# The first expert of a mixture-of-experts loop in another order

## The diff under test

The second bias of blocks 0 to 2 is made right after the first two up blocks, and that of the others between later products. `combine` of the last two groups moves, and writes to another bank. The output products, multiplies, roundings and low parts of the first two halves follow one list, `EARLY` (half, chunk): chunks 0 and 1 of both halves, then chunk 2 of both; the last two stand among the up products of the second expert's first half.

```diff
-        LN_BANK, TOKEN_BANK, COMB_BANK = 4, 5, 2
+        LN_BANK, TOKEN_BANK = 4, 5
+        def comb_bank(g):
+            return norm_bank(GROUPS - 1) if g >= GROUPS - 2 else 2
...
-        COMBINED = {(0, 1): GROUPS - 2, (1, 1): GROUPS - 1}
+        EARLY = [(0, 0), (0, 1), (1, 0), (1, 1), (0, 2), (1, 2)]
...
+            def second_biases(t):
+                s, n = blocks[t]
+                pe.wait_ge(r_s["ct"], max(-(-(s + n) // GN), GROUPS - 2))
+                pe.matmul(ps[:, t, 0:n], b2_sb[:, :], combT[:, s:s + n], start=True, stop=False, skip_group_check=True)
+            def early_down(k):
+                n, c = EARLY[k]
+                for t in range(2 * c, 2 * c + 2):
+                    down(k - c, t, (0, n), n)
...
-            for j in range(2):
-                for t in range(NB):
-                    up(j * NB, t, (0, j), j or t >= 2)
-                    if (j, t) in COMBINED:
-                        combine(COMBINED[j, t])
-            pe.wait_ge(r_s["ct"], GROUPS)
-            for t, (s, n) in enumerate(blocks):
-                mm = pe.matmul(ps[:, t, 0:n], b2_sb[:, :], combT[:, s:s + n], start=True, stop=False, skip_group_check=True)
-            mm.then_inc(r_s["b2"], 1)
-            for t in range(NB):
-                down(0, t, (0, 0), 0)
-            for n in range(2, 5):
+            for t in range(2):
+                up(0, t, (0, 0), False)
+            for t in range(3):
+                second_biases(t)
+            up(0, 2, (0, 0), True)
+            pe.wait_ge(r_s["sub"], GROUPS)
+            combine(GROUPS - 2)
+            up(0, 3, (0, 0), True)
+            second_biases(3)
+            for t in range(4, NB):
+                up(0, t, (0, 0), True)
+            for t in range(2):
+                up(NB, t, (0, 1), True)
+            combine(GROUPS - 1)
+            early_down(0)
+            for t in range(2, 4):
+                up(NB, t, (0, 1), True)
+            early_down(1)
+            second_biases(4)
+            for t in range(4, NB):
+                up(NB, t, (0, 1), True)
+            second_biases(5)
+            early_down(2)
+            early_down(3)
+            pe.wait_ge(w_split, 2)
+            for c in range(NG):
+                for t in range(2 * c, 2 * c + 2):
+                    up(2 * NB, t, (1, 0), True)
+                if c < 2:
+                    early_down(4 + c)
+            for n in range(3, 5):
                 step(n, n % 4)
...
-            for n in range(2):
-                for t in range(NB):
-                    gelu(n, t, n, n)
-                    if (n, t) in COMBINED:
-                        combine(COMBINED[n, t])
+            def early_high(k):
+                n, c = EARLY[k]
+                high(k, c, n, False)
+            for t in range(3):
+                gelu(0, t, 0, 0)
+            combine(GROUPS - 2)
+            gelu(0, 3, 0, 0)
+            early_high(0)
+            for t in range(4, NB):
+                gelu(0, t, 0, 0)
+            early_high(1)
+            for t in range(2):
+                gelu(1, t, 1, 1)
+            combine(GROUPS - 1)
+            for t in range(2, 4):
+                gelu(1, t, 1, 1)
+            early_high(2)
+            for t in range(4, NB):
+                gelu(1, t, 1, 1)
+            early_high(3)
+            act.wait_ge(b1_ready, 2)
             for c in range(NG):
-                high(c, c, 0, False)
-            for c in range(NG - 1):
-                high(NG + c, c, 1, False)
-            step(2, 0, False, False)
-            step(3, 1, False, False)
+                act.wait_ge(lo_done, EARLY.index((0, c)) + 1)
+                for t in range(2 * c, 2 * c + 2):
+                    gelu(2, t, 0, 2)
+                if c < 2:
+                    early_high(4 + c)
+                if c:
+                    high(2 * NG + c - 1, c - 1, 0, True)
+            act.wait_ge(down_done, EARLY.index((0, 2)) + 1)
+            step(3, 1)
...
-            for n in range(4):
-                step(n, n, None, n == 0, n // 2)
+            for k, (n, c) in enumerate(EARLY):
+                mul(k, c, n, 0, None, n == 0, 2 * (n * NG + c) + 2)
+                if k == 1:
+                    hidden_biases(1, 1)
+                if k:
+                    n, c = EARLY[k - 1]
+                    low(k - 1, c, n)
+            for n in range(2, 4):
+                step(n, n, None, n // 2)
```

More of the change, by code:

```diff
@@ L660, in combine @@
                 for k, at_col in enumerate(rt_cols):
-                    mm = pe.transpose(ps[0:E, COMB_BANK, at_col:at_col + P], comb[:, (g * RT + k) * E:(g * RT + k + 1) * E],
+                    mm = pe.transpose(ps[0:E, comb_bank(g), at_col:at_col + P], comb[:, (g * RT + k) * E:(g * RT + k + 1) * E],
                                       ident[:, :])
@@ L875, in combine @@
                 act.wait_ge(r_s["t"], g + 1)
-                act.activation(combT[:, g * GN:(g + 1) * GN], ps[0:E, COMB_BANK, 0:GN], ACT.Copy).then_inc(r_s["ct"], 1)
+                act.activation(combT[:, g * GN:(g + 1) * GN], ps[0:E, comb_bank(g), 0:GN], ACT.Copy).then_inc(r_s["ct"], 1)
             def probabilities(g):
@@ L997, in high, with step @@
                 act.activation(g_hi[:, gs, s:s + n], gbuf[:, gs, s:s + n], ACT.Copy).then_inc(hi_done, 1)
-            def step(n, gs, first, early, q=None):
+            def step(n, gs, q=None):
                 b = n if q is None else q
                 if b % 2 == 0:
-                    act.wait_ge(b1_ready, n // 2 + 1 if q is None else 2 * i + q // 2 + 1)
+                    act.wait_ge(b1_ready, 2 * i + q // 2 + 1)
                 for c in range(NG):
-                    if not early:
-                        act.wait_ge(lo_done, (n - 2) * NG + c + 1)
+                    act.wait_ge(lo_done, (n - 2) * NG + c + 1)
                     gelu(n, 2 * c, gs, b)
@@ L1008, in step @@
                     if c == 0:
-                        if not first:
-                            high(n * NG - 1, NG - 1, 1 - gs, b >= 3 or q is not None)
+                        high(n * NG - 1, NG - 1, 1 - gs, True)
                     else:
-                        high(n * NG + c - 1, c - 1, gs, not early)
+                        high(n * NG + c - 1, c - 1, gs, True)
             act.wait_ge(b1_ready, 1)
-            for n in range(2):
-                for t in range(NB):
-                    gelu(n, t, n, n)
-                    if (n, t) in COMBINED:
-                        combine(COMBINED[n, t])
-            for c in range(NG):
-                high(c, c, 0, False)
-            for c in range(NG - 1):
-                high(NG + c, c, 1, False)
-            step(2, 0, False, False)
-            step(3, 1, False, False)
+            def early_high(k):
[19 more added lines that the diff above has]
+            act.wait_ge(b1_ready, 2)
+            for c in range(NG):
+                act.wait_ge(lo_done, EARLY.index((0, c)) + 1)
[7 more added lines that the diff above has]
+            step(3, 1)
             with act.Fori(1, HALVES // 4) as i:
                 for q in range(4):
-                    step(4 * i + q, q % 2, False, False, q)
+                    step(4 * i + q, q % 2, q)
             high(HALVES * NG - 1, NG - 1, 1, True)
@@ L1219, in _, with mul @@
                 route(Z, q)
-            def mul(m, c, gs, cs, loaded, first):
+            def mul(m, c, gs, cs, loaded, first, gelus=None):
                 s, n = chunks[c]
@@ L1227, in mul @@
                     dve.wait_ge(c_loaded[cs], loaded)
-                dve.wait_ge(gelu_done, 2 * m + 2)
+                dve.wait_ge(gelu_done, 2 * m + 2 if gelus is None else gelus)
                 dve.tensor_tensor(gbuf[:, gs, s:s + n], gbuf[:, gs, s:s + n], cbuf[:, cs, s:s + n],
@@ L1237, in low, with step @@
                                   ALU.subtract).then_inc(lo_done, 1)
-            def step(n, q, loaded, first, e=None):
+            def step(n, q, loaded, e=None):
                 for c in range(NG):
@@ L1246, in step @@
                         low(n * NG + c - 1, c - 1, q % 2)
-                    elif not first:
+                    else:
                         low(n * NG - 1, NG - 1, 1 - q % 2)
-            for n in range(4):
-                step(n, n, None, n == 0, n // 2)
+            for k, (n, c) in enumerate(EARLY):
[7 more added lines that the diff above has]
+                step(n, n, None, n // 2)
             with dve.Fori(1, HALVES // 4 - 1) as i:
                 for q in range(4):
-                    step(4 * i + q, q, 16 * i, False, 2 * i + q // 2)
+                    step(4 * i + q, q, 16 * i, 2 * i + q // 2)
             for q in range(4):
                 n = HALVES - 4 + q
-                step(n, q, 16 * (n // 4), False, n // 2 if q < 2 else None)
+                step(n, q, 16 * (n // 4), n // 2 if q < 2 else None)
             low(HALVES * NG - 1, NG - 1, 1)
```

## The program it belongs to

```python
h = jax.nn.gelu(jnp.einsum('td,edh->teh', xt, w1) + b1, approximate=False)
y = jnp.einsum('teh,ehd->ted', h, w2) + b2
out = jnp.einsum('ted,te->td', y, comb)
```

## Where the time went without the edit

| | |
|---|---|
| time, median of 3 runs | 1301.58 us (1301.45 to 1304.19) |
| profiled execution: time, span | 1302.34 us, 1300.6 us |
| TensorE busy | 1258.7 us, 97% of the span |
| VectorE busy | 1105.6 us, 85% |
| ScalarE busy | 955.5 us, 73% |
| GpSimd busy | 329.2 us, 25% |
| granted TensorE clock, mean | 0.979 |

### Profiler output for the unedited kernel

The page is one execution under the profiler, slowest core; times in us unless marked ns, Lnnn a source line. Parts: engine busy times, 40 slices in busy tenths (PEclk is TensorE's granted clock), DMA queues, the critical chain, the costliest instruction groups (busy, mean ns, idle before and its releaser), DMA issues.

```text
span 1300.6 us, 21744 instructions
## 1 busy us (share of the span) xinstructions
PE 1258.7 (97%) x6828; PEld 1042.2 (80%) x6828; DVE 1105.6 (85%) x1350; ACT 955.5 (73%) x1453; POOL 329.2 (25%) x290
## 2 busy tenths in 40 slices
PE   6999996699999999999999999999999999999998
PEld 6888884468888888888888888888888888888886
DVE  3457775479999999999999999999999999999997
ACT  3456654368887888878888778888788887888876
POOL 2334443212222222222222222222222222222220
PEclk8999997599999999999999999999999999999999
DMA  8322100233333323333333333333333333333321
GB/s 192 83 72 61 37 2 1 81 99 110 109 109 109 109 109 109 109 109 112 111 112 116 111 115 113 118 114 113 112 111 109 109 109 109 109 109 109 109 101 47
DMA packets 44850, 129.69 MB, mean 100 GB/s; under 512 B 4818, under 2 KB 32786, under 8 KB 36754
## 3 DMA queue, kind: packets, MB, share of 16 engines
q1 hardware_dynamic: 44566, 128.49, 30.0%
q10 hardware_dynamic: 252, 0.77, 0.3%
HBM read 126.98 MB, written 2.26 MB: 99 GB/s over the span
## 4 chain that ended last, share of the span: by engine, by line
PE 92%; DVE 3%; DMA 1%; POOL 1%; issue 1%; ACT 1%; SPq 0%; DVEq 0%; ACTq 0%; POOLq 0%
PE ps L756 14%; PE ps L746 13%; PE ps L747 13%; PE ps L745 13%; PE ps L758 13%; PE ps L757 13%; PE ps L484 2%; PE ps L500 2%; PE ps L501 1%; PE ps L502 1%; PE ps L585 1%; PE ps L522 1%; PE ps L573 1%; PE ps L508 1%; PE ps L515 1%
## 5 line engine op out<-in xcount | busy, mean ns | idle before, releaser
L988 ACT ACTIVATE gbuf<-ps,b_col 128x512 f32<-128x512 f32 (+1 forms) x768 | 512.3, 667 | 200.3 <-PE ps L747 200.0
L1229 DVE TENSOR_TENSOR gbuf<-gbuf,cbuf 128x1024 f32<-128x1024 f32 (+1 forms) x384 | 512.2, 1334 | 70.9 <-ACT gbuf L988 59.0
L1236 DVE TENSOR_TENSOR parts_lo<-gbuf,parts_hi 128x1024 fp32r<-128x1024 f32 (+1 forms) x384 | 475.2, 1238 | 6.1 <-ACT parts_hi L997 6.1
L997 ACT ACTIVATE parts_hi<-gbuf 128x1024 fp32r<-128x1024 f32 (+1 forms) x384 | 390.0, 1016 | 5.6 <-DVE gbuf L1229 5.6
L756 PE MATMUL ps<-parts_lo,w_hi 128*128 128x512 f32 (+1 forms) x768 | 300.2, 391 | 1.4 <-DVE parts_lo L1236 1.2
L745 PE MATMUL ps<-x_lo,w_hi 128*128 128x512 f32 (+1 forms) x768 | 293.9, 383 | 3.6 <-ACT gbuf L988 3.5
L746 PE MATMUL ps<-x_hi,w_lo 128*128 128x512 f32 (+1 forms) x768 | 295.4, 385 | 0.0
L747 PE MATMUL ps<-x_hi,w_hi 128*128 128x512 f32 (+1 forms) x768 | 294.7, 384 | 0.0
L758 PE MATMUL ps<-parts_hi,w_hi 128*128 128x512 f32 (+1 forms) x768 | 293.6, 382 | 0.0
L757 PE MATMUL ps<-parts_hi,w_lo 128*128 128x512 f32 (+1 forms) x768 | 292.8, 381 | 0.0
L373 POOL TENSOR_TENSOR pool_tick<-eps_cols 128x1 f32<-128x1 f32 x62 | 12.1, 195 | 766.4 <-PE ps L758 766.4
(11 more groups left out here) (131 smaller groups left out, 854.1 us busy)
## 6 DMA issues: line engine op xcount, KB each, us to landing
cbuf<-comb_scratch SPq DMA_DIRECT2D x62, 1472.0 KB, 6.4
w_raw<-in_L_ffn_w SPq DMA_DIRECT2D x128, 128.0 KB, 5.9
gbuf<-in_x SPq DMA_DIRECT2D x30, 256.0 KB
gbuf<-in_x SPq DMA_DIRECT2D x30, 112.0 KB
cbuf<-comb_scratch SPq DMA_DIRECT2D x4, 512.0 KB, 4.9
out_y<-cbuf SPq DMA_DIRECT2D x5, 256.0 KB, 2.8
W_raw<-in_L_tok_W SPq DMA_DIRECT2D x1, 1024.0 KB, 6.0
cbuf<-comb_scratch SPq DMA_DIRECT2D x2, 448.0 KB, 4.3
```

The source lines that it names most:

```text
L988: act.activation(gbuf[:, gs, s:s + m], ps[:, 6 + t % 2, 0:m], ACT.Gelu, bias=b1_col[:, b, :]).then_inc(gelu_done, 1)
L997: act.activation(g_hi[:, gs, s:s + n], gbuf[:, gs, s:s + n], ACT.Copy).then_inc(hi_done, 1)
L1229: dve.tensor_tensor(gbuf[:, gs, s:s + n], gbuf[:, gs, s:s + n], cbuf[:, cs, s:s + n], ALU.mult).then_inc(mul_done, 1)
L1236: dve.tensor_tensor(g_lo[:, gs, s:s + n], gbuf[:, gs, s:s + n], g_hi[:, gs, s:s + n].bitcast(F32), ALU.subtract).then_inc(lo_done, 1)
```

## A guess before measuring

At the start of the expert loop TensorE was taken to stand on its own products except one 3.52 us wait. New waits of 7.4 us less 4.5 us gained made about 2.9 us longer: 1304.5 us, between 1302.0 and 1307.5.

## Timing with the edit

The edit cost 0.53% of the run time.

The changed kernel takes 1309.6 us (median of 6 runs, 1306.79 to 1310.31) against 1301.76 us before (6 runs, 1301.45 to 1304.19); the ratio is 1.0053, 95% interval 1.0042 to 1.0063. It is slower, and by more than the range of the prediction allowed.

What follows compares the result with a forecast made beforehand.

Steps and rivals of the forecast that it cites:

- the two long waits: TensorE before the last chunk's early output products: idle for GELU, rounding, low part and hops, about 2.8 us, twice, 5.6 us.
- The other new waits: TensorE: second chunk of the first half waits about 0.8 us for a low part, fourth early product about 1 us.
- the first wait: TensorE's 3.52 us wait for the first GELU, start of expert loop: three bias blocks fill about 2.6 us.
- The step that failed: the clock: TensorE after the first GELU's wait: with it filled the clock should stay up, saving 1.3 us on six products.
- the clock's fall behind the new waits: TensorE: two waits close together may also cost the clock for a while; no size given.
- Its gains of 2.6, 1.3 and 0.48 us: Start of expert loop: wait filled by biases, clock kept up, one later TensorE stop saved; 4.5 us at most.
- The strongest other way: New TensorE waits shorter, filled wait and clock counting in full: 1298.5 us, faster; chance of faster 0.12.

## Looking back

### Why the prediction named the right cause and missed the size

- **The main cause: two waits and the low clock behind them.** In the changed order an output product of the last chunk stands right behind two up blocks, and ScalarE rounds that chunk only after the GELU of the second. TensorE stood 2.74 us twice, and then worked at a granted clock of 0.50 for about 3 us each time. With ScalarE's rounding put ahead of those GELUs, and nothing else touched, the kernel took 1299.94 us instead of 1309.6, less than the 1301.8 us of the kernel before.
- **The length of the two long waits was right.** The prediction added GELU, rounding, low part and hops to 2.8 us, twice, since TensorE can't run ahead of them; the trace shows 2.74 us twice. The other new waits, forecast at 1.8 us, came to 1.3 us: the two that it named, at 0.8 and 1 us, were 0.23 and 0.53, and 0.24 and 0.32 us in front of up products came in addition. The three bias blocks took 2.6 us off the first wait, as forecast. By waits alone the forecast was 4.3 us longer (7.4 less 2.6 and 0.5), and the trace has 3.7.
- **The step that failed: the clock, with the wrong sign.** The prediction booked 1.3 us as saved, because a filled first wait should keep the clock up, and named the clock's fall behind the new waits only as a possibility beside the sum. By its own numbers 0.9 us of that first wait stayed idle. (Its gains of 2.6, 1.3 and 0.48 us also add up to 4.4, not 4.5 us, and six products at 0.20 us each are 1.2; that is small beside the miss.) In the profiled execution the clock fell in both places. The 0.93 us that stayed idle were followed by 3.3 us at 0.50, as the 3.52 us before had been by 2.9; and the two new waits added about 3 us each at 0.50. In all the clock cost 3.4 us instead of giving 1.3: a miss of 4.7 us, about as much as the whole distance from the forecast of 2.9 us to the 7.5 us of that stretch; the shorter waits (0.6 us) and what neither sum holds (0.4 us) nearly cancel.
- **That idle time brings the clock down was shown.** With the two waits left as long as they were (3.13 us from the last up product to the output product in both kernels) but filled with products that nothing reads, the granted clock stayed at 1.00 and the kernel took 1304.77 us instead of 1309.6; in the profiled executions the clock's share of the stretch is 2.9 us, the waits' 5.1. The Trainium skill, page "TensorE: Matmul & The Clock Gate", section "HAM oscillation — how this bites in real kernels", describes a kernel whose bursts of products each stand behind a wait for a transfer and start at the low clock every time. The rows here agree for the two waits of 2.74 us: 0.43 us from product to product behind each, about 0.23 us when they were filled.
- **The strongest other way, 1298.5 us with the filled wait and the clock counted in full, was not this kernel's.** Without the two waits the order measured 1299.94 us, and 1299.79 us with the first wait filled to its end, still 1.3 us or more above that number.
- **Moving the biases alone gains nothing that can be told.** With the three bias blocks moved alone the kernel took 1300.89 us, ratio 0.9994 (0.9983 to 1.0004): TensorE came 3.4 us earlier to the output products, the last gates only 1.3 us earlier, and it waited up to 2.07 us for low parts behind them. That the new chunk order is what turns this into a gain is argued, not shown.
- **Left open.** Executions of one kernel differ by some 3 to 7 us, with mean clocks from 0.973 to 0.981 for the kernel with the rounding first, and the clock's share of the two waits is 2.9 us by the profiled executions and 4.8 us by the medians; where each of the unprofiled ones lost its clock wasn't seen.

### What to carry to other kernels

When products are put into another order, follow each in-order engine, not the data alone: here a chunk was ready 4.9 us before ScalarE's place in the order let it be rounded, and ScalarE stood idle for 3.77 us of that. Ahead of an engine that needs a chain of three others, leave as much of its own work as the chain is long, or put the chain's first link ahead of whatever waits on that same engine. A new wait of 2.74 us on TensorE cost its length plus about 1.5 us for the clock behind it here; price a similar one so, and count nothing for a clock that "should stay up" while part of the wait stays idle.

### What the runs showed of the hardware

In the changed kernel a wait of 0.93 us on TensorE was followed by 3.3 us at a granted clock of 0.50. One of 0.69 us at about the same place, in the kernel with the biases moved alone, was not followed by a low clock, and with five fp32 products in place of the wait the clock stayed up too. So the clock's fall could not be read from the length of such a gap.

The clock did not fall when a wait began. In the changed kernel it was still 1.00 from 283.0 to 283.5 us, when TensorE had stood idle since 281.0 us, and it fell just before the products came, so they paid nearly the whole cost. With the biases moved alone it fell 1.5 us after a wait of 2.07 us had ended, among running products. Twelve fp32 products of 128 columns took 2.84 us and fitted into a wait of 2.74 us without moving what followed it: 3.13 us from the last up product to the output product with and without them.
